# Two transformer layers on one core: chunk maps stored by head, expert choice and y's squares moved, FFN1 and MLP interleaved

## Chip, cores, metric

One core of a Trainium2 chip. The metric is the time of one execution on the device in microseconds; all data are float32.

## The reference, cut to what matters

Two layers, each of the form x = x + attention(layernorm(x)) + ffn(layernorm(x)), on 4 sequences of 1024 tokens of width 128.

```python
# layer 0, attention: a delta rule over time, 16 heads of 8
S = S + b_t * (k_t[:, None] * (v_t - k_t @ S)[None, :]);  o_t = q_t @ S
# layer 0, ffn: one of 8 experts for each token, by the largest router probability
y = relu(norm(x) @ W1[e] + b1[e]) @ W2[e] + b2[e], times the probability
# layer 1, attention
x2, x1, v = split(short_conv(rmsnorm(u) @ in_proj.T))
y = ((long_conv(x1 * v, h) + x1 * v * D_skip) * x2) @ out_proj.T + u
out = y + (gelu(rmsnorm(y) @ l1.T) * (rmsnorm(y) @ l2.T)) @ l3.T        # the MLP
# layer 1, ffn: two of 8 experts, each a low-rank addition to a shared wi
inter = x @ wi.T + bi + (x @ A[e].T) @ B[e].T
out += (sum of the two top scores) * (relu(inter) @ wo.T + bo)  for each of the two e
```

## The kernel before

The order of all work is written out by hand for each engine's queue (SP, VectorE = DVE, ScalarE = ACT, TensorE = PE, GpSimd = POOL); semaphores join the queues. Each queue runs its instructions in order. The 4096 tokens stand as 32 tiles (T) of 128, which most loops take in 8 strips (NS = 8) of 4 tiles, 512 columns (SC). The stages follow one another:

- **Delta rule** (to about 357 us). Each sequence is cut into 32 chunks (C) that run beside one another, one on each of 128 partitions (4 sequences x 32 chunks). After 32 steps each chunk holds, for each of 16 heads, a map of its state (128 numbers: 64 of a matrix and 64 of own values).
- **Chain of the chunks.** The maps have to be turned from (sequence, chunk) on partitions to (sequence, head) on partitions, through memory: SP writes them to `maps` in rows of a chunk (L278), waits, and reads them by head with 16 DMAs into `chainM` and `chainN` (L285, L288), in runs of 64 and of 32 numbers. DVE then goes through 30 steps of three instructions (L589 to L592) to get each chunk's starting state. SP writes these to `states` (L296) and reads them back by chunk (L300); DVE sorts them (L597, `states_sorted`), PE turns them (L1370).
- **FFN0** (`ffn0_tile`, PE L1323 to L1351) runs on PE, ACT and POOL (its scatters of y to memory, L1755) from 357 us on, beside the chain. PE's queue has 17 tiles (`STATES_AT` = 16), then the wait for `states_sorted`, then the 6 tiles left, strip by strip with `inter`. SP fetches the weights of tile 6 and later after the reads of the maps. ACT's `gate_out(j)` (L977) waits for the scatters of tile j - 2.
- **Long filter.** ACT, DVE and PE; DVE's scan (L734) and then nine times `conv_taps(0, m)` (L676), beside PE's convolutions (L1526, L1530). Behind it on DVE stands the expert choice of FFN1, 17 instructions in a chain (L740 to L757, `picks_ready`). Then PE turns y (`yT`, L1543) and DVE multiplies (L763), PE projects (L1551) and DVE adds the residual (L770, `y_ready`); between these adds DVE sums the squares (L773) that ACT makes (L1082), and ACT takes the root (L1085).
- **FFN1.** For each strip PE does `ranks` (L1564, L1569), `first_pick` (L1577, L1583), `second_pick` (L1590) and, one strip late, `down1` (L1599); DVE masks (`mask_ranks`, L785), ACT does 8 Relus (L1110) and weighs (`weigh`, L1120), POOL adds the two picks' hidden values (`add_hidden`, L1805, L1813). PE starts it when all of y and the picks are ready.
- **MLP.** DVE scales y (`scale_y`, L795), PE turns it (`turn_zm`, L1622), ACT copies it out (`take_zm`, L1141), PE does `mlp_hidden` (L1631, L1633), ACT the gelus (L1148), DVE their product (L805), PE `mlp_out` (L1642), DVE the last sum (`finish`, L812), SP sends it. PE starts it after `pe.wait_ge(s("ffn1_in"), NS + 1)`, that is after the last `weigh`. POOL then adds all of FFN1's output to x in one instruction (L1817) and y strip by strip (L1820).

## Time and profile before

| | |
|---|---|
| median of 3 runs | 856.06 us (853.72, 856.06, 860.81) |
| the profiled execution | 862.27 us |
| its span | 860.4 us |
| busy: PE, PEld, DVE, ACT, POOL | 742.8, 483.6, 532.6, 385.4, 404.5 us |
| mean granted clock of PE | 0.924 of full speed |

The span goes from the first to the last instruction of the profiled execution. PE is TensorE's matmuls, PEld its weight loads, which lie beside them. Times in the rows count from the start of the span. "Granted clock" is the share of TensorE's full clock (2.4 GHz) that it was given; 0.50 is 1.2 GHz. `state` in a row stands for the PSUM banks ps0 to ps3.

### The profile page before, as it was taken

What the parts mean: (1) busy time and instruction counts of PE and PEld (TensorE: products, weight loads), DVE (VectorE), ACT (ScalarE), POOL (GpSimd) and SP (SyncE); (2) the same over time, 40 slices, a digit from 0 to 9 for tenths busy, and PEclk for the clock granted to TensorE, in tenths of its full rate; (3) what the DMA queues carried; (4) which work ended last, traced back from release to release, by engine and by line L of the source; (5) the groups of instructions that cost most, each with busy time, mean ns of one, the idle gap of its engine ahead of it and who ended that gap; (6) DMA issues with size and microseconds to landing.
All of it is one profiled execution on the core that took longest, in us unless ns stands there. A gap on an engine that the chain in (4) does not pass through costs nothing.

```text
span 860.4 us, 9704 instructions
## 1 busy us (share of the span) xinstructions
PE 742.8 (86%) x3328; PEld 483.6 (56%) x3328; DVE 532.6 (62%) x824; ACT 385.4 (45%) x665; POOL 404.5 (47%) x333
## 2 busy tenths in 40 slices
PE   3997998889998777799799975769977999996998
PEld 1653454444554434578689844448764556563565
DVE  7459989999999999239544557863784010105342
ACT  1523534344552423478635328545425555553331
POOL 1116497557997989835512361331043423346200
PEclk9989999999999999999979857886989999998999
DMA  8000002004000102995340041000000000000001
GB/s 314 1 0 1 0 2 98 1 1 157 17 19 10 64 13 57 186 185 162 111 149 2 1 152 26 1 0 1 1 1 1 0 1 1 1 1 1 24 24 49
DMA packets 31997, 39.45 MB, mean 46 GB/s; under 512 B 19208, under 2 KB 25224, under 8 KB 31504
## 3 DMA queue, kind: packets, MB, share of 16 engines
q1 hardware_dynamic: 29456, 34.63, 14.7%
q0 software_dynamic: 2496, 4.24, 1.6%
q8 instruction: 25, 0.41, 0.2%
q14 instruction: 20, 0.16, 0.1%
HBM read 30.92 MB, written 11.91 MB: 50 GB/s over the span
## 4 chain that ended last, share of the span: by engine, by line
PE 49%; DVE 35%; issue 7%; POOL 3%; SPq 2%; DMA 2%; ACT 2%; DVEq 0%; ACTq 0%; POOLq 0%; PEldq 0%
DVE ps L548 6%; DVE tK L555 6%; DVE tK L541 5%; PE ps L1383 4%; PE state L1254 4%; PE ps L1185 3%; PE ps L1599 3%; PE state L1583 3%; PE state L1577 3%; PE state L1590 3%; PE state L1642 3%; DVE pred L589 2%; PE ps L1633 2%; PE state L1332 2%; PE state L1631 2%
## 5 line engine op out<-in xcount | busy, mean ns | idle before, releaser
L1725 POOL TENSOR_TENSOR tI<-tJ,tDE 128x512 f32<-128x512 f32 x128 | 161.3, 1293 | 69.6 <-ACT tJ L909 69.1
L1254 PE MATMUL state<-tK,fx 128*128 128x512 f32 x256 | 134.0, 648 | 39.4 <-DVE tK L555 39.0
L909 ACT ACTIVATE tJ<-state 128x1024 f32<-128x1024 f32 x64 | 65.4, 1023 | 125.2 <-DVE tK L541 122.1
L1254 PEld LDWEIGHTS state<-tK,fx 128*128 128x128 f32 x256 | 48.2, 202 | 106.4 <-DVE tK L555 64.3
L1185 PE MATMUL ps<-tC,wt 128*128 128x512 f32 x192 | 94.4, 612 | 1.2 <-ACT tC L879 0.8
L541 DVE TENSOR_TENSOR tK<-state,tFG 128x1024 f32<-128x1024 f32 x62 | 75.2, 1213 | 13.1 <-PE state L1254 12.6
L548 DVE TENSOR_REDUCE ps<-tK 128x128 f32<-128x1024 f32 x64 | 78.3, 1224 | 1.1
L555 DVE TENSOR_TENSOR tK<-tFG,ps 128x1024 f32<-128x1024 f32 x64 | 77.7, 1215 | 1.1
L1805 POOL TENSOR_TENSOR tK<-tJ 128x512 f32<-128x512 f32 x28 | 34.6, 1268 | 80.0 <-PE ps L1599 65.8
L1268 PEld LDWEIGHTS ps<-fx,tI 128*128 128x128 f32 x512 | 57.8, 141 | 18.9 <-issue 16.4
L1268 PE MATMUL ps<-fx,tI 128*128 128x128 f32 x512 | 61.2, 273 | 2.0 <-ACT tFG L914 2.0
L785 DVE TENSOR_TENSOR stage<-ps,tK 128x512 f32<-128x512 f32 x8 | 5.5, 691 | 88.9 <-PE ps L1569 88.9
L1185 PEld LDWEIGHTS ps<-tC,wt 128*128 128x128 f32 x192 | 35.9, 199 | 38.3 <-issue 36.4
L1755 POOL DMA_INDIRECT y<-tC,tBH x32 | 32.3, 1010 | 46.7 <-ACT tC L977 41.8
L1110 ACT ACTIVATE tJ<-state,wt 128x512 f32<-128x512 f32 x64 | 44.0, 688 | 20.7 <-PE state L1583 15.2
L853 ACT ACTIVATE stage<-ps,biasq 128x512 f32<-128x512 f32 x24 | 16.4, 687 | 50.1 <-PE ps L1185 50.1
L1383 PEld LDWEIGHTS ps<-tFG,tDE 128*128 128x128 f32 x256 | 34.3, 219 | 1.5 <-issue 1.5
L1712 POOL DMA_INDIRECT xs<-tBH,slot x32 | 31.7, 990 | 7.4 <-issue 6.9
L1383 PE MATMUL ps<-tFG,tDE 128*128 128x32 f32 x256 | 34.6, 304 | 0.0
L795 DVE TENSOR_TENSOR stage<-tFG,small 128x512 f32 (+1 forms) x8 | 14.6, 1830 | 29.4 <-PEq L1647 29.3
L1755 POOL DMA_INDIRECT y<-tC x14 | 15.6, 1114 | 35.3 <-ACT tC L977 33.2
L625 DVE TENSOR_TENSOR tFG<-ps,tFG 128x512 f32<-128x512 f32 x8 | 9.6, 1204 | 34.2 <-PE ps L1383 34.2
(270 smaller groups left out, 1496.9 us busy)
## 6 DMA issues: line engine op xcount, KB each, us to landing
tBH<-experts SPq DMA_DIRECT2D x12, 514.5 KB, 5.4
tDE<-experts SPq DMA_DIRECT2D x11, 514.5 KB, 5.3
xs<-blank SPq DMA_DIRECT2D x1, 2990.0 KB, 16.1
...
tA<-x SPq DMA_DIRECT2D x1, 2048.0 KB, 7.7
tBH<-y SPq DMA_DIRECT2D x1, 2048.0 KB, 7.6
...
```

Source lines behind the costliest of these rows:

```text
L541: v.tensor_tensor(half(k_prod, hf), half(state if t else seed, hf), over_j(k_tm[:, t * P + hf * 64:t * P + (hf + 1) * 64]), ALU.mult).then ...
L548: link(v.tensor_reduce(pred_of(hf), half(k_prod, hf), AX.X, ALU.add))
L555: v.tensor_tensor(half(outer, hf), over_j(kb_tm[:, t * P + hf * 64:t * P + (hf + 1) * 64]), pred_of(hf).unsqueeze(3).broadcast_to([P, H // ...
L909: a.activation(copies[t % 2][:, hf * HALF:(hf + 1) * HALF], state[:, hf * HALF:(hf + 1) * HALF], ACT.Copy).then_inc(s(f"state_copied{hf}"), 1)
L1110: a.activation(tJ[:, c:c + SC], ps[f][:], ACT.Relu, bias=V["bi"][:, f:f + 1]).then_inc(s("h1_ready"), 1)
L1185: last = t_.matmul(ps[5 + n if g < 2 else 5][:], lhsT=fold0[:, tap * 3 * P + n * P:tap * 3 * P + (n + 1) * P], rhs=tC[:, g * SC + tap * P: ...
L1254: last = t_.matmul(state[:, c:c + SC], lhsT=F["nident"], rhs=outer[:, c:c + SC], start=False, stop=True, skip_group_check=True)
L1268: last = t_.matmul(ps[7][:, n * P:(n + 1) * P], lhsT=by_k[t % 2][:, k, n, :], rhs=ident, is_transpose=True, start=k == 0, stop=k == HD - 1)
L1383: last = t_.matmul(ps[6 + u][:, k * T:(k + 1) * T], lhsT=wide[u][:, k * P:(k + 1) * P], rhs=qmt[:, n * ST + a + b * C, :], start=True, sto ...
L1725: last = g.tensor_tensor(out, half(copies[t % 2], hf)[:, :, n * HD:(n + 1) * HD, :], q.unsqueeze(2).broadcast_to([P, H // 2, HD, HD]), ALU ...
L1755: g.indirect_dma_start(y0_d, bass.IndirectOffsetOnAxis(ap=tile_rows(j, n).bitcast(mybir.dt.uint32)[:, P:P + 1], axis=0), y_tile[j % 2][:, ...
L1805: g.tensor_tensor(to[:, f * SC:(f + 1) * SC], tJ[:, f * SC:(f + 1) * SC], tJ[:, (FS + f) * SC:(FS + f + 1) * SC], ALU.add).then_inc(s("hsu ...
```

## The change

It has four parts. (1) `maps` is stored by head: 4 DMAs write it, one for each sequence, in runs of 128 numbers; 2 DMAs read it, each into 64 partitions, with one run of 4096 numbers (16 KB) for each partition. Both halves read all of a head's numbers, and two copies on DVE take each half's own values out; the chain's other tiles move from tJ to tI. (2) The expert choice is cut up: 9 of its instructions stand ahead of DVE's scan, the other 8 between `conv_taps(0, 1)` and `conv_taps(0, 5)`. (3) ACT's squares of y stand behind `spread_picks(0)`, DVE's sums of them behind `mask_ranks(0)`, the root on ACT behind strip 2 of FFN1, the reciprocal on DVE behind strip 4; PE no longer waits for all of y and the picks ahead of FFN1, but `first_pick(0)` waits for a bank's strip of y each time. (4) PE puts `turn_zm(0)` and `mlp_hidden(0)` ahead of and between the last two `down1`, the last of which writes bank ps0 in place of ps4; gelus go to tI; the MLP's loops are written out; POOL adds y and FFN1's output strip by strip during FFN1.

```diff
@@ -226,10 +226,13 @@
-chainN, chainS, chainM = tJ[:, 0:1024], tJ[:, 1024:2048], tJ[:, 2048:4096]
+chain_in, chainN, chainS = tJ, tI[:, 0:1024], tI[:, 1024:2048]
+def down_bank(i):
+    return ps[4][:] if i < NS - 1 else ps[0]
@@ -275,18 +278,14 @@
         sp.wait_ge(s(f"state_copied{hf}"), T)
-    sp.dma_start(maps_d.rearrange("b c h n -> (b c) h n"),
-                 last_copy.rearrange("p (h n) -> p h n", h=H)).then_inc(maps_out, 16)
-    sp.wait_ge(maps_out, 16)
+    for b in range(B):
+        sp.dma_start(maps_d[b].rearrange("h c n -> c h n"),
+                     last_copy[b * C:(b + 1) * C, :].rearrange("p (h n) -> p h n", h=H)).then_inc(maps_out, 16)
+    sp.wait_ge(maps_out, 16 * B)
     sp.wait_ge(s("out_summed"), T)
     for half in range(2):
-        for b in range(B):
-            p0 = half * 64 + b * H
-            sp.dma_start(chainM[p0:p0 + H, :].rearrange("h (c n) -> h c n", c=C),
-                         maps_d[b][:, :, 0:64].rearrange("c h n -> h c n")).then_inc(maps_in, 16)
-            n0 = 64 + half * 32
-            sp.dma_start(chainN[p0:p0 + H, :].rearrange("h (c n) -> h c n", c=C),
-                         maps_d[b][:, :, n0:n0 + 32].rearrange("c h n -> h c n")).then_inc(maps_in, 16)
+        sp.dma_start(chain_in[half * B * H:(half + 1) * B * H, :],
+                     maps_d.rearrange("b h c n -> (b h) (c n)")).then_inc(maps_in, 16)
     for j in range(WB, STATES_AT + 1):
@@ -578,14 +577,20 @@
-    dve.wait_ge(maps_in, 16 * 4 * B)
+    dve.wait_ge(maps_in, 16 * 2)
     v.memset(chainS[:, 0:32], 0.0)
+    for n in range(2):
+        own = slice(n * B * H, (n + 1) * B * H)
+        v.tensor_copy(chainN[own].rearrange("p (c n) -> p c n", c=C),
+                      chain_in[own].rearrange("p (c n) -> p c n", c=C)[:, :, 64 + 32 * n:96 + 32 * n]
+                      ).then_inc(s("own_values"), 1)
+    dve.wait_ge(s("own_values"), 2)
     v.tensor_copy(chainS[:, 32:64], chainN[:, 0:32]).then_inc(s("chained"), 1)
...
         nxt = chainS[:, (c + 1) * 32:(c + 2) * 32]
-        mc = chainM[:, c * 64:(c + 1) * 64].rearrange("p (j k) -> p k j", k=HD)
+        mc = chain_in[:, c * J * HD:c * J * HD + 64].rearrange("p (j k) -> p k j", k=HD)
         link(v.tensor_tensor(chain_prod, prev.unsqueeze(2).broadcast_to([P, HD // 2, HD, HD]),
@@ -727,6 +732,25 @@
+    weight, second = small[:, 6 * T:7 * T], small[:, 7 * T:8 * T]
+    def pick_best(best, pick):
+        link(v.tensor_reduce(best, prob, AX.X, ALU.max))
+        link(v.tensor_tensor(pick, prob, over_e(best), ALU.is_equal))
+        link(v.tensor_tensor(pick, pick, desc, ALU.mult))
+    def keep_first(pick):
+        link(v.tensor_reduce(top, pick, AX.X, ALU.max))
+        link(v.tensor_tensor(pick, pick, over_e(top), ALU.is_equal))
+    dve.wait_ge(s("exp_ready"), 2)
+    link(v.tensor_reduce(top, prob, AX.X, ALU.add))
+    link(v.reciprocal(top, top))
+    link(v.tensor_tensor(prob, prob, over_e(top), ALU.mult))
+    pick_best(weight, one)
+    keep_first(one)
+    link(v.scalar_tensor_tensor(out=prob, in0=one, scalar=-4.0, in1=prob, op0=ALU.mult, op1=ALU.add))
     dve.wait_ge(s("filters_ready"), 1)
@@ -735,26 +759,16 @@
     for m in range(NS + 1):
+        if m == 2:
+            pick_best(second, two)
+        elif m == 3:
+            keep_first(two)
+        elif m == 4:
+            link(v.tensor_tensor(two, two, one, ALU.subtract))
+        elif m == 5:
+            link(v.tensor_tensor(weight, weight, second, ALU.add))
+            v.tensor_scalar(V["bo1"], V["bo1"], 2.0, None, ALU.mult).then_inc(s("picks_ready"), 1)
         conv_taps(0, m, x2T, [ps[0], ps[1], ps[4][:]])
-    dve.wait_ge(s("exp_ready"), 2)
-    link(v.tensor_reduce(top, prob, AX.X, ALU.add))
-    link(v.reciprocal(top, top))
-    link(v.tensor_tensor(prob, prob, over_e(top), ALU.mult))
-    for n, pick in ((0, one), (1, two)):
-        best = small[:, (6 + n) * T:(7 + n) * T]
-        link(v.tensor_reduce(best, prob, AX.X, ALU.max))
-        link(v.tensor_tensor(pick, prob, over_e(best), ALU.is_equal))
-        link(v.tensor_tensor(pick, pick, desc, ALU.mult))
-        link(v.tensor_reduce(top, pick, AX.X, ALU.max))
-        link(v.tensor_tensor(pick, pick, over_e(top), ALU.is_equal))
-        if n == 0:
-            link(v.scalar_tensor_tensor(out=prob, in0=pick, scalar=-4.0, in1=prob, op0=ALU.mult, op1=ALU.add))
-    link(v.tensor_tensor(two, two, one, ALU.subtract))
-    weight = small[:, 6 * T:7 * T]
-    link(v.tensor_tensor(weight, weight, small[:, 7 * T:8 * T], ALU.add))
-    v.tensor_scalar(V["bo1"], V["bo1"], 2.0, None, ALU.mult).then_inc(s("picks_ready"), 1)
@@ -763,18 +777,10 @@
     ms = small[:, 8 * T:9 * T]
-    for i in range(NS + 1):
-        if i < NS:
-            dve.wait_ge(s("yo_done"), i + 1)
-            y = tG[:, i * SC:(i + 1) * SC]
-            v.tensor_tensor(y, ps[i % 4][:], y, ALU.add).then_inc(s("y_ready"), 1)
-        if i >= 1:
-            dve.wait_ge(s("y_squared"), i)
-            v.tensor_reduce(ms[:, (i - 1) * ST:i * ST],
-                            tDE[:, (i - 1) * SC:i * SC].rearrange("p (t n) -> p t n", t=ST),
-                            AX.X, ALU.add).then_inc(s("ms_ready"), 1)
-    dve.wait_ge(s("rms_ready"), 1)
-    link(v.reciprocal(ms, ms))
+    for i in range(NS):
+        dve.wait_ge(s("yo_done"), i + 1)
+        y = tG[:, i * SC:(i + 1) * SC]
+        v.tensor_tensor(y, ps[i % 4][:], y, ALU.add).then_inc(s("y_ready"), 1)
@@ -787,14 +793,23 @@
         mask_ranks(i, i % 2)
+        if i == 0:
+            for j in range(NS):
+                dve.wait_ge(s("y_squared"), j + 1)
+                v.tensor_reduce(ms[:, j * ST:(j + 1) * ST],
+                                tDE[:, j * SC:(j + 1) * SC].rearrange("p (t n) -> p t n", t=ST),
+                                AX.X, ALU.add).then_inc(s("ms_ready"), 1)
+        elif i == 4:
+            dve.wait_ge(s("rms_ready"), 1)
+            link(v.reciprocal(ms, ms))
     def scale_y(i, u):
+        if i < 2:
+            dve.wait_ge(s("h1_done"), 2 * FS * (NS - 1))
         dve.wait_ge(s("zm_turned"), i + 1)
-        dve.wait_ge(s("y1_done"), NS + 1)
@@ -802,13 +817,13 @@
-            v.tensor_tensor(tK[0:FT, c:c + SC], tJ[0:FT, c:c + SC],
+            v.tensor_tensor(tK[0:FT, c:c + SC], tI[0:FT, c:c + SC],
@@ -816,11 +831,10 @@
     gate_hidden(0, 0)
-    with dve.Fori(0, NS // 2 - 1) as m:
-        for u in range(2):
-            scale_y(2 * m + u + 2, u)
-            gate_hidden(2 * m + u + 1, 1 - u)
-            finish(2 * m + u)
+    for i in range(NS - 2):
+        scale_y(i + 2, i % 2)
+        gate_hidden(i + 1, 1 - i % 2)
+        finish(i)
     gate_hidden(NS - 1, 1)
@@ -1077,17 +1091,10 @@
             start_taps(0, k + 2, x2T, [ps[0], ps[1], ps[4][:]])
-    for i in range(NS):
-        act.wait_ge(s("y_ready"), i + 1)
-        a.activation(tDE[:, i * SC:(i + 1) * SC], tG[:, i * SC:(i + 1) * SC],
-                     ACT.Square).then_inc(s("y_squared"), 1)
-    act.wait_ge(s("ms_ready"), NS)
-    a.activation(small[:, 8 * T:9 * T], small[:, 8 * T:9 * T], ACT.Sqrt, bias=eps6,
-                 scale=1.0 / P).then_inc(s("rms_ready"), 1)
     act.sem_inc(s("h1_ready"), FS)
     act.sem_inc(s("axs_ready"), 1)
-    act.wait_ge(s("picks_ready"), 1)
+    act.sem_inc(s("pick_turned"), 1)
+    act.sem_inc(s("axm_ready"), 1)
@@ -1117,13 +1124,20 @@
         for j in range(ST):
-            last = a.activation(tB[:, i * SC + j * P:i * SC + (j + 1) * P], ps[4][:, j * P:(j + 1) * P], ACT.Copy,
+            last = a.activation(tB[:, i * SC + j * P:i * SC + (j + 1) * P], down_bank(i)[:, j * P:(j + 1) * P], ACT.Copy,
                                 scale=weight[:, i * ST + j:i * ST + j + 1])
...
-    act.sem_inc(s("pick_turned"), 1)
-    act.sem_inc(s("axm_ready"), 1)
+    def square_y(i):
+        act.wait_ge(s("y_ready"), i + 1)
+        a.activation(tDE[:, i * SC:(i + 1) * SC], tG[:, i * SC:(i + 1) * SC],
+                     ACT.Square).then_inc(s("y_squared"), 1)
+    act.wait_ge(s("picks_ready"), 1)
+    act.wait_ge(s("yT_done"), NS)
     spread_picks(0)
+    for i in range(NS):
+        square_y(i)
     take_ranks(0)
@@ -1133,8 +1147,10 @@
         hidden1(i, 1)
-    weigh(NS - 2)
-    weigh(NS - 1)
+        if i == 2:
+            act.wait_ge(s("ms_ready"), NS)
+            a.activation(small[:, 8 * T:9 * T], small[:, 8 * T:9 * T], ACT.Sqrt, bias=eps6,
+                         scale=1.0 / P).then_inc(s("rms_ready"), 1)
@@ -1145,17 +1161,17 @@
-            a.activation(tJ[0:FT, c:c + SC], ps[2 + f][0:FT, :],
+            a.activation(tI[0:FT, c:c + SC], ps[2 + f][0:FT, :],
...
     take_zm(0, 0)
-    with act.Fori(0, NS // 2 - 1) as m:
-        for u in range(2):
-            gelus(2 * m + u, u)
-            take_zm(2 * m + u + 1, 1 - u)
-    gelus(NS - 2, 0)
-    take_zm(NS - 1, 1)
-    gelus(NS - 1, 1)
+    weigh(NS - 2)
+    for i in range(NS):
+        gelus(i, i % 2)
+        if i == 0:
+            weigh(NS - 1)
+        if i + 1 < NS:
+            take_zm(i + 1, (i + 1) % 2)
@@ -1554,8 +1570,6 @@
     pe.sem_inc(s("y1_done"), 1)
-    pe.wait_ge(s("y_ready"), NS)
-    pe.wait_ge(s("picks_ready"), 1)
@@ -1573,6 +1587,8 @@
         for f in range(FS):
+            if i == 0:
+                pe.wait_ge(s("y_ready"), NS - FS + f + 1)
             pe.wait_ge(s("h1_ready"), i * 2 * FS + f + 1)
@@ -1594,7 +1610,7 @@
         for j in range(ST):
-            o = ps[4][:, j * P:(j + 1) * P]
+            o = down_bank(i)[:, j * P:(j + 1) * P]
             for f in range(FS):
@@ -1609,15 +1625,10 @@
     second_pick(NS - 1, 1)
-    down1(NS - 2, tK)
-    down1(NS - 1, tJ)
-    pe.wait_ge(s("h1_ready"), NS * 2 * FS + FS)
...
         pe.wait_ge(s("zmT_ready"), i + 1)
-        pe.sem_inc(s("waits_apart"), 1)
         for j in range(ST):
@@ -1628,6 +1639,8 @@
             pe.wait_ge(s("gated_ready"), i * 3 + f + 1)
+            if i == 0 and f == 2:
+                pe.wait_ge(s("ffn1_in"), NS)
             t_.matmul(ps[2 + f][0:FT, :], lhsT=V["l1T"][:, f * FT:(f + 1) * FT], rhs=zmT,
@@ -1643,20 +1656,22 @@
-    pe.wait_ge(s("ffn1_in"), NS + 1)
     pe.sem_inc(s("zm_turned"), 2)
     pe.sem_inc(s("zmT_ready"), 1)
+    pe.wait_ge(s("h1_ready"), NS * 2 * FS + FS)
     turn_zm(0, 0)
+    down1(NS - 2, tK)
     mlp_hidden(0, 0)
+    down1(NS - 1, tJ)
     turn_zm(1, 1)
-    with pe.Fori(0, NS // 2 - 1) as m:
-        for u in range(2):
-            mlp_hidden(2 * m + u + 1, 1 - u)
-            turn_zm(2 * m + u + 2, u)
-            mlp_out(2 * m + u, u)
-    mlp_hidden(NS - 1, 1)
-    mlp_out(NS - 2, 0)
-    mlp_out(NS - 1, 1)
+    for i in range(NS):
+        if i + 1 < NS:
+            mlp_hidden(i + 1, (i + 1) % 2)
+        if i + 2 < NS:
+            turn_zm(i + 2, i % 2)
+        if i == 0:
+            pe.wait_ge(s("ffn1_in"), NS + 1)
+        mlp_out(i, i % 2)
@@ -1805,20 +1820,30 @@
+    def add_y(i):
+        pool.wait_ge(s("y_ready"), i + 1)
+        xi = tA[:, i * SC:(i + 1) * SC]
+        link(g.tensor_tensor(xi, xi, tG[:, i * SC:(i + 1) * SC], ALU.add))
+    def add_ffn1(i):
+        pool.wait_ge(s("ffn1_in"), i + 2)
+        xi = tA[:, i * SC:(i + 1) * SC]
+        g.tensor_tensor(xi, xi, tB[:, i * SC:(i + 1) * SC], ALU.add).then_inc(s("residual_ready"), 1)
     for i in range(NS - 1):
         add_hidden(i, tK)
+        add_y(i)
+        if i >= 3:
+            add_ffn1(i - 3)
...
                         tJ[:, (FS + f) * SC:(FS + f + 1) * SC], ALU.add).then_inc(s("hsum_ready"), 1)
-    pool.wait_ge(s("ffn1_in"), NS + 1)
-    link(g.tensor_tensor(tA[:], tA[:], tB[:], ALU.add))
-    for i in range(NS):
-        pool.wait_ge(s("y_ready"), i + 1)
-        g.tensor_tensor(tA[:, i * SC:(i + 1) * SC], tA[:, i * SC:(i + 1) * SC],
-                        tG[:, i * SC:(i + 1) * SC], ALU.add).then_inc(s("residual_ready"), 1)
+    add_y(NS - 1)
+    for i in range(NS - 4, NS):
+        add_ffn1(i)
@@ -1904,7 +1929,7 @@
-    maps = nc.dram_tensor("maps", (B, C, H, J * HD), mybir.dt.float32, kind="Internal").ap()
+    maps = nc.dram_tensor("maps", (B, H, C, J * HD), mybir.dt.float32, kind="Internal").ap()
```

## Rows read from the trace of the kernel before

**Rows 1.** Chain that ended last, 345 to 445 us: start, us, what.

```profile
356.82 0.33 SPq L285
...
372.04 7.68 DMA tJ<-maps
```

**Rows 2.** Timeline of PE, 350 to 445 us; last column: idle before, and its releaser.

```profile
382.12 1.99 PE L1332 MATMUL state<-tC,tBH 128*128 128x256 f32 x8 [1.42 <-ACT tC L954]
...
430.77 1.97 PE L1370 MATMUL ps<-fx,tK 128*128 128x128 f32 x8 [5.54 <-DVE tK L597]
...
436.52 0.38 PE L1323 MATMUL state<-fx,tC 128*128 128x128 f32 x2
```

**Rows 3.** Timeline of ACT, the same stretch.

```profile
379.53 0.63 ACT L977 ACTIVATE tC<-ps,tBH 128x128 f32<-128x128 f32 x2 [2.55 <-DMA y<-tC,tBH]
```

**Rows 4.** Timeline of SP's queue, 372 to 445 us: DMA issues.

```profile
420.32 4.37 SPq L296 DMA_DIRECT2D states<-tJ  x8
```

**Rows 5.** DMA issues of the whole span: KB of each, us from issue to landing.

```profile
tBH<-y SPq DMA_DIRECT2D x1, 2048.0 KB, 7.6
...
maps<-tJ SPq DMA_DIRECT2D x1, 1024.0 KB, 3.8
```

**Rows 6.** Timelines of ACT, DVE and PE, 575 to 662 us.

```profile
598.30 0.42 ACT L1069 ACTIVATE gates<-gates 128x256 f32<-128x256 f32 x1
...
603.36 4.99 DVE L734 TENSOR_TENSOR_SCAN tFG<-stage,ps 128x512 f32<-128x512 f32 x4 [10.19 <-PE ps L1508]
...
620.22 0.35 DVE L676 SCALAR_TENSOR_TENSOR tI<-state,wt,tI 128x128 f32<-128x128 f32 x1 [0.83 <-ACT tI L1043]
...
628.80 2.06 PE L1543 MATMUL ps<-fx,tDE 128*128 128x128 f32 x16 [0.69 <-ACT tDE L1077]
```

**Rows 7.** Chain that ended last, 560 to 662 us.

```profile
627.53 0.48 DVE tI L676
...
635.07 0.69 DVE tI L763
...
642.81 0.59 DVE small L773
...
651.86 2.04 PE ps L1564 x2
...
655.23 3.43 PE state L1577 x8
...
658.66 0.86 PE ps L1564 x2
```

**Rows 8.** Timelines of ACT and POOL within one FFN1 tile.

```profile
698.51 1.14 ACT L1120 ACTIVATE tBH<-ps,small 128x128 f32<-128x128 f32 x4 [2.88 <-PE ps L1599]
...
698.56 4.95 POOL L1805 TENSOR_TENSOR tK<-tJ 128x512 f32<-128x512 f32 x4 [10.67 <-PE ps L1599]
```

**Rows 9.** Chain that ended last, 755 us to the end.

```profile
771.21 3.59 PE ps L1599 x32
...
781.72 9.33 DVE stage L795
...
791.18 1.06 PE state L1622 x4
...
804.06 0.86 PE state L1631 x2
...
809.22 0.44 PE state L1622 x4
...
809.65 2.68 PE state L1642 x24
```

**Rows 10.** Timelines of POOL and DVE, 736 us to the end.

```profile
781.11 9.38 POOL L1817 TENSOR_TENSOR tA<-tA,tBH 128x4096 f32<-128x4096 f32 x1 [6.73 <-ACT tBH L1120]
...
792.75 1.19 DVE L795 TENSOR_TENSOR stage<-tFG,small 128x512 f32 x1
```

**Rows 11.** Busy time by window: PE, PEld, DVE, ACT, POOL, granted clock (PEclk), DMA share, GB/s.

```profile
636.00:638.00 2.00, 2.00 (x10) 2.00 (x10) 2.00 (x4) 0.00 (x0) 2.00 (x1) 0.50 0.00 0
```

More of the change, by code:

```diff
@@ L810, in finish @@
                 dve.wait_ge(s("residual_ready"), i + 1)
-                xi = tA[:, ds(i * SC, SC)]
+                xi = tA[:, i * SC:(i + 1) * SC]
                 v.tensor_tensor(xi, xi, ps[0][:], ALU.add).then_inc(s("result_ready"), 1)
```

5 lines of the change are left out of this document (3 added, 2 removed).

## The prediction

> **What bounds the kernel now.** I read the page's shares and slices, then the chain of waits in order of time, then the timelines of the stretches that the diff touches. No engine binds the whole span; PE is the bound wherever it isn't kept waiting. So I look for the places where PE stands still, or runs at the lower granted clock after a standstill, and ask who was late. The diff touches three such places.
>
> First, the states. SP's first read of the maps is issued at 356.82; the last of 16 is issued at 372.04 and lands 7.68 later, at 379.72 [rows 1]: 22.9 us for 8192 short runs. DVE's chain runs until SP can write the states at 420.32 [rows 4], so it takes 40.6; from there to the first PE instruction that uses them, at 430.77, are 10.45 more. PE had waited 5.54, so it had finished tile 16 of FFN0 at 425.23 [rows 2]. There is also a smaller stall of 1.42 at 380.7, behind ACT [rows 2], where ACT's `gate_out` had waited 2.55 for a scatter of y that went out during the reads [rows 3].
>
> Second, the way from the filter into FFN1. The last `conv_taps` ends at 628.01; the 17 instructions of the expert choice end at 635.07, where DVE multiplies the first turned strip [rows 7], though PE had begun to turn strips at 628.80 [rows 6]. After that pause PE's clock is 0.50 [rows 11]. Each add of y then shares DVE with a sum of squares of 0.59. FFN1 starts at 651.86, again at the low clock: its first pair of matmuls takes 2.04, the same pair 0.86 a strip later. The first wi matmul starts at 655.23 [rows 7].
>
> Third, the border of FFN1 and MLP. PE ends `second_pick(7)` at 771.21 and starts `mlp_hidden(2)`, from where the loop is regular, at 804.06 [rows 9]: 32.85 us. In between stands `scale_y(1)` with 9.33 on the chain [rows 9], a DVE instruction with two SBUF inputs that ends when POOL's single add of 9.38 does [rows 10].
>
> **The change, part by part.** *States.* The reads are again issued when the outputs are summed, near 357.2. Moved bytes rise from 1.5 to 2 MB, but as 128 runs of 16 KB. The nearest row is the read of y0, 128 partitions and 2 MB: 7.6 [rows 5]. So they land at 364.8. The write was one DMA of 3.8 [rows 5], ahead of the reads by 4.9; now it is four DMAs with 2048 runs of 512 B. Bounds: no later than now, or, at the rate of the short reads (22.9 / 8192 a run), 5.7, with issues about 2 us late at most. The two copies of 64x1024 on DVE are in no row; a DVE add of 128x512 takes 0.69 [rows 7], so at twice the elements 1.4 each is a high bound and 0.7 a low one: 1.5 to 2.8 for both. The chain itself keeps its instructions: 364.8 + 1.5 + 40.6 = 407, the states are usable at 417.3. PE comes to that wait at 425.23, or at 423.8 if the small stall goes (the reads are over before the first scatter). So there are 6.5 us to spare, and even all the high bounds (2 + 1.3) leave 3. What is late next is PE itself, with FFN0.
>
> The Trainium skill speaks against two reads of 64 partitions (SBUF — State Buffer, "Door 1: The DMA port swizzle" and "Can I just issue two DMAs to hit both halves?"): partitions 0 to 63 reach half of the SBUF ports, 1 MiB into them was measured at 196 GB/s, and two such DMAs run one after the other. By that, an estimate from the page, the reads take 10.7 us and not 7.6, and the reserve is 3.4 and not 6.5; the sum would be the same, but rival 1 comes nearer. No run here shows it yet.
>
> What PE saves: before, from 425.23 to the start of tile 18 at 436.52 are 11.3 us [rows 2], with 8 transposes and 8 matmuls of 256 columns in them. At the full clock these take 2 x 0.44 [rows 9] and about 1.8 (1.99 with overlap, rows 2): 2.7. 11.3 - 2.7 = 8.6, and 1.4 for the small stall: **10.0**. SP's queue: the fetches of experts 6 to 16 stand behind fewer issues, and the wait for the chain is passed at about 407, when the fetch of expert 16 is out. The states' DMAs now meet scatters of y; what that can cost is the 1.4 again.
>
> *Expert choice.* Its 17 instructions take 7.06 in all, some 0.45 each. Nine go ahead of the scan: the Exp ends at 598.72, nine take 4.0, and the scan starts at 603.36 when PE's chunks are done [rows 6]: hidden with 0.6 to spare. The other eight: three of them ahead of `conv_taps(0, 2)` are 1.37, two 0.91, one 0.45, two 0.45. DVE idles 0.83 in each of these steps, waiting for ACT [rows 6], so the first delays DVE by 0.5, the second keeps it there, and by m = 4 it is made up; PE needs the banks over a microsecond later. Cost nothing; without that cover, 3.0.
>
> *y.* PE turns a strip in 0.52 (2.06 / 4), so DVE can multiply from 629.4, at 0.69 a strip [rows 7]; PE, held by DVE from strip 4 on only by fractions, has turned all at 632.8. It then projects: 16 matmuls of 128x128 took 3.59 [rows 9], 4 of them 0.9, eight strips 7.2: 640.0. DVE only adds y now, faster than PE. PE goes on with `ranks(0)` at 640.0, its picks having been spread by ACT at 634; 0.86 and 0.87 later, at the full clock as PE has had no pause, the wi matmuls start: 641.7. ACT's squares are done 0.7 after the last y, at 641.3; `take_ranks(0)` and the mask (0.6 + 1.3) end at 643.3, before the LoRA matmuls at 645.1. 655.23 - 641.7 = **13.5**. DVE's eight sums (4.7) stand behind the first mask; the next mask is wanted a strip, 15.6 us, later. The root needs a table load and itself, 1.6, on ACT behind strip 2, where ACT waits 2.88 for `down1` [rows 8]. POOL's two adds a strip are 2.5 in an idle time of 10.67 [rows 8]. All three cost nothing. POOL's 16 us for the bias move ahead, to 628 to 644; the DVE instructions beside them take one SBUF input, and such ones weren't held before.
>
> *Border.* From 771.21: `scale_y(0)` starts when PE's increment comes, with POOL adding strip 7 beside it; such a one took 1.19 among POOL's short adds [rows 10]. PE starts to turn at 772.7. Then 0.44 + 3.59 (`down1(6)`) + 5.16 (`mlp_hidden(0)`, six of 0.86) + 3.59 (`down1(7)`) + 0.44 = 785.9. The next wait: ACT must weigh strip 7 (1.14) and copy zm (0.70), to 787.6, so PE waits 1.7. Then 5.16 + 0.44 + 2.68 = 795.9 where it was 804.06 [rows 9]: **8.2**. New waits: `mlp_hidden(0)`, third part, for `weigh(6)`, which ends 1.2 after `down1(6)` and is wanted 3.4 after it; POOL's last adds end about 789, the first `finish` needs them at 796. Both waits for PE (1.5, 1.7) are shorter than the pauses after which the clock fell.
>
> Sum: 10.0 + 13.5 + 8.2 = 31.7. The profiled execution, 862.27, becomes 830.6. It lies 6.2 above the median of the runs; the stalls stand in each execution, so I take the same from the median: 856.06 - 31.7 = **824.4**.
>
> **The rivals.** *1. The states stay late.* If the new reads land more than 6.5 after 364.8, PE waits again. For: the port rule takes half of that reserve; the write of maps in four parts is in no row. Against: it takes both and more. If they took the old 22.9, nothing of the 10 would be left: 834.4. Chance 8%.
>
> *2. A new wait at the border or the entry to FFN1 turns into a pause long enough for the clock.* For: `scale_y` against POOL's queue of adds back to back. The Trainium skill says (SBUF — State Buffer, "Who interferes with whom") that whichever starts first holds the shared port for its whole instruction; by that rule `scale_y` can wait a whole POOL instruction each time. The rows have such a hold at 9.33 and at 1.19. Price: of 8.2, about 5 are lost: 829.5. Against: POOL's instructions are short there now. Chance 9%.
>
> *3. The clock falls otherwise.* Low-clock stretches also occur without a pause, in the stage after the states (the clock line of the page's slices), and my sum keeps them as they are. Fewer of them would give about 6 more: 818, 8%; more of them 6 less: 830.5, 8%.
>
> *4. Slower than before.* One mechanism: FFN1 and MLP run with almost no pause for 190 us, and their full clock came each time after a pause. A low clock doubles the work (2.04 against 0.86). If it holds for over 32 us of full-clock work there, nothing is left, and from 41 us on the kernel is over 1% slower; at 50 us: 874. Against: within FFN1 PE was never idle before either, and the chain has its matmuls at the short duration throughout. Chance 2%. *5. The parts don't do what they say* (a semaphore keeps the old order at `picks_ready` or the maps), about 845: 2%, within 1% of before for 1.
>
> **How the numbers follow.** Forecast 63%, 821 to 828; the rivals as above. A measurement of this kernel can tell about 1% from no change. The range takes in the fewer low-clock stretches and rivals 2 and 3: 816 to 833. Faster by over 1% (under 847.5) 0.96, within 1% 0.02, slower 0.02.
>
> **What would show it.** Two reads of maps that land before 371, and no PE wait in front of the transposes of the states (L1370); DVE's scan still starting at once after PE's chunks; PE's turning of y with no gap of 5; wi matmuls some 14 us after the last convolution instead of 27; between the last `second_pick` and `mlp_hidden(2)` 24.7 us and not 32.9, with no DVE instruction over 2 us. The prediction is wrong if PE still waits for states, if the clock row shows 0.50 in FFN1, or if the scan starts late.

## The result, and the profile after

| | before | after |
|---|---|---|
| median of the runs, us | 858.27 (853.72 to 860.81, 4) | 829.47 (823.17 to 832.22, 4) |
| ratio, 95% interval | | 0.9644, 0.9599 to 0.9689 |
| profiled execution: time, span | 862.27, 860.4 | 828.68, 826.9 |
| mean granted clock | 0.924 | 0.936 |

The medians take in every execution; the ratios here and below leave out those more than 1.5% above the fastest of their kernel, and run 4's profile is of such a one. The change is faster by 3.6%. 824.4 was forecast, with 816 to 833 as the range: 829.47 lies inside the range, but outside the 821 to 828 that the forecast held most likely. Of the 5.1 us between them 2.2 are the starting point (856.06 was the median of three executions, 858.27 is that of four), and 2.9 are a smaller saving (28.8 and not 31.7). A second comparison on another chip gave 827.18 against 857.63, ratio 0.9621 (0.9577 to 0.9665).

I split the span at six marks on TensorE that both kernels have, and read each mark's time in both timelines. FFN0 starts where its first rows are turned; tile 18 is the first behind the transposes of the states.

| stretch | before | after | saved | forecast |
|---|---|---|---|---|
| start to the first row turn of FFN0 | 356.58 | 354.51 | 2.07 | 0 |
| to tile 18 | 79.94 | 70.88 | 9.06 | 10.0 |
| to the first transposition of yT | 192.28 | 192.25 | 0.03 | 0 |
| to the first projection matmul | 10.48 | 3.85 | 6.63 | } 13.5 |
| to the first wi matmul | 15.78 | 8.88 | 6.90 | } |
| to the end of `second_pick(7)` | 116.15 | 116.15 | 0 | 0 |
| to the end of TensorE | 85.82 | 77.02 | 8.80 | 8.2 |

Each column is one profile. The first 2.07 are no work of the change: the delta-rule stage ends between 352.5 and 360.5 in the profiles below, with the same code. The three parts sum to 31.4 where 31.7 were forecast.

**States.** Timelines of SP's queue, DVE and PE of the changed kernel (start, us, engine, line; in brackets the idle time before and who ended it):

```profile
349.88 3.12 SPq L282 DMA_DIRECT2D maps<-tJ  x4
356.31 1.14 SPq L287 DMA_DIRECT2D tJ<-maps  x2
369.15 0.09 DVE L581 MEMSET tI<- 128x32 f32 x1 [21.49 <-DMA tJ<-maps]
369.16 1.37 DVE L584 COPY tI<-tJ 64x1024 f32<-64x1024 f32 x2
...
421.97 1.09 PE L1386 MATMUL ps<-fx,tK 128*128 128x128 f32 x8 [0.63 <-DVE tK L602]
423.59 1.75 PE L1348 MATMUL state<-tC,tDE 128*128 128x256 f32 x7 [0.52 <-issue]
...
425.39 0.38 PE L1339 MATMUL state<-fx,tC 128*128 128x128 f32 x2
```

The reads landed 12.84 after their issue, not 7.6: before it was 22.9 [rows 1]. PE's wait of 5.54 [rows 2] is 0.63; the reserve of 6.5 is gone. The DMA engines were taken for 0.87 of the time and moved 193 GB/s (columns as in [rows 11]):

```profile
356.00:364.00 8.00, 6.83 (x34) 5.78 (x33) 0.00 (x0) 4.86 (x12) 5.33 (x1) 1.00 0.87 193
```

**Filter to FFN1.** DVE, then PE:

```profile
591.14 0.42 DVE L752 SCALAR_TENSOR_TENSOR gates<-gates 128x256 f32<-128x256 f32 x1
592.21 4.99 DVE L758 TENSOR_TENSOR_SCAN tFG<-stage,ps 128x512 f32<-128x512 f32 x4 [0.65 <-PE ps L1524]
...
590.97 3.71 PE L1524 MATMUL ps<-tK,tFG 128*64 128x128 f32 x64
...
617.64 4.01 PE L1559 MATMUL ps<-fx,tDE 128*128 128x128 f32 x32 [0.69 <-ACT tDE L1091]
621.49 7.31 PE L1567 MATMUL state<-wt,tI 128*128 128x128 f32 x64
```

PE in the kernel before, in the same place:

```profile
635.81 3.68 PE L1543 MATMUL ps<-fx,tDE 128*128 128x128 f32 x16 [4.95 <-DVE tI L763]
639.28 8.15 PE L1551 MATMUL state<-wt,tI 128*128 128x128 f32 x64
651.86 2.04 PE L1564 MATMUL ps<-tC,wt 128*128 128x512 f32 x2 [4.42 <-ACTq L1125]
```

The ninth instruction of the choice ends 0.65 before PE's chunks let the scan start: the 0.6 of the forecast. Then PE turns y in one go (4.01 for 32 transposes, no gap), projects in 7.31, and its clock is 1.00 where it was 0.50 [rows 11], the lower of its two levels (1.2 GHz). Before, PE stood still twice here, for 4.95 and for 4.42.

**Border.** PE and DVE:

```profile
747.29 0.66 PE L1633 MATMUL state<-fx,stage 128*128 128x128 f32 x4 [0.78 <-ACT tJ L1117]
...
762.05 1.11 PE L1644 MATMUL state<-stage,wt 128*112 128x512 f32 x2 [1.37 <-ACT stage L1157]
...
744.02 1.29 DVE L810 TENSOR_TENSOR stage<-tFG,small 128x512 f32<-128x512 f32 x2 [16.92 <-PE state L1606]
```

The staging (`scale_y`) of 9.33 that ended with GpSimd's add [rows 9, 10] is 1.29 for two. It ends at 745.31, ahead of the end of `second_pick(7)` (746.52), so PE's first wait here, 0.78, is not for the staging but for ACT's last Relu (L1117); the second is 1.37 for ACT's copy of zm (L1157). 1.5 and 1.7 were forecast, and `mlp_hidden(2)` starts 24.05 after `second_pick(7)` (24.7 forecast, 32.85 before).

### The profile page after: what moved, and what is told of

Same layout as the page of the kernel before. It is cut to its first block, busy times and chain, and to the rows that moved or that the text cites. A ratio compares the mean times of both kernels' runs of the same rounds, so it can differ in the third digit from the quotient of the medians.

```text
span 826.9 us, 9595 instructions
## 1 busy us (share of the span) xinstructions
PE 730.9 (88%) x3328; PEld 476.8 (58%) x3328; DVE 522.5 (63%) x826; ACT 382.2 (46%) x663; POOL 404.8 (49%) x340
## 4 chain that ended last, share of the span: by engine, by line
PE 52%; DVE 33%; issue 6%; DMA 3%; POOL 3%; ACT 1%; SPq 1%; DVEq 0%; POOLq 0%; ACTq 0%
DVE ps L547 6%; DVE tK L554 6%; DVE tK L540 5%; PE ps L1201 5%; PE ps L1399 4%; PE state L1270 4%; PE state L1606 3%; PE state L1599 3%; PE state L1593 3%; PE ps L1615 3%; PE state L1655 3%; PE ps L1646 2%; DVE pred L594 2%; PE state L1644 2%; PE state L1348 2%
## 5 line engine op out<-in xcount | busy, mean ns | idle before, releaser
L1270 PE MATMUL state<-tK,fx 128*128 128x512 f32 x256 | 130.1, 632 | 38.8 <-DVE tK L554 38.3
L1201 PE MATMUL ps<-tC,wt 128*128 128x512 f32 x192 | 98.4, 634 | 1.2 <-ACT tC L893 0.8
L540 DVE TENSOR_TENSOR tK<-state,tFG 128x1024 f32<-128x1024 f32 x62 | 75.3, 1215 | 11.8 <-PE state L1270 11.4
L1117 ACT ACTIVATE tJ<-state,wt 128x512 f32<-128x512 f32 x64 | 44.0, 687 | 20.7 <-PE state L1599 15.2
L820 DVE TENSOR_TENSOR tK<-tI,ps 112x512 f32<-112x512 f32 x24 | 16.4, 687 | 34.3 <-PE ps L1646 24.9
```

The lines of the kernel that those rows point to most:

```text
L540: v.tensor_tensor(half(k_prod, hf), half(state if t else seed, hf), over_j(k_tm[:, t * P + hf * 64:t * P + (hf + 1) * 64]), ALU.mult).then ...
L1117: a.activation(tJ[:, c:c + SC], ps[f][:], ACT.Relu, bias=V["bi"][:, f:f + 1]).then_inc(s("h1_ready"), 1)
L1201: last = t_.matmul(ps[5 + n if g < 2 else 5][:], lhsT=fold0[:, tap * 3 * P + n * P:tap * 3 * P + (n + 1) * P], rhs=tC[:, g * SC + tap * P: ...
L1270: last = t_.matmul(state[:, c:c + SC], lhsT=F["nident"], rhs=outer[:, c:c + SC], start=False, stop=True, skip_group_check=True)
```

## The experiments

Each is an edit of the changed kernel, so a part that is taken back shows its price. The intervals of the timed ratios reach 3 to 8 us to each side; so the stretches of the table above carry the verdicts, each from one profile.

**1. Maps as before.** `maps` (B, C, H, ...) again, one write, 16 reads, no own copies:

```
-    sp.dma_start(chain_in[half * B * H:(half + 1) * B * H, :],
-                 maps_d.rearrange("b h c n -> (b h) (c n)"))          # x2
+    sp.dma_start(chainM[p0:p0 + H, :]..., maps_d[b][:, :, 0:64]...)    # x8
+    sp.dma_start(chainN[p0:p0 + H, :]..., maps_d[b][:, :, n0:n0 + 32]...)  # x8
```

> The changed kernel with the chain maps stored and read as before (2 KB and 1 KB pieces, sixteen reads). If the earlier states are worth what the stage ledger says, the start of tile 18 of the first FFN moves back by 8 to 10 us and so does the end: about 838 us, ratio to the kernel before 0.973 to 0.978, and TensorE waits about 5.5 us for the sorted states again. Rival (the two kernels differ there by something else, such as the delta-rule stage, and the states were hidden anyway): under 3 us longer than the changed kernel, no wait above 3 us.

Ratio 0.9723 (0.9667 to 0.978), median 835.61. DVE's chain, then PE:

```profile
376.48 0.09 DVE L585 MEMSET tJ<- 128x32 f32 x1 [25.79 <-DMA tJ<-maps]
...
427.36 1.97 PE L1384 MATMUL ps<-fx,tK 128*128 128x128 f32 x8 [3.00 <-DVE tK L600]
429.40 3.75 PE L1346 MATMUL state<-tC,tDE 128*128 128x256 f32 x8
```

PE busy, PEclk, DMA share and GB/s, here (429 to 433) and in the changed kernel (421 to 426):

```profile
429.00:433.00 4.00, 3.93 (x11) 0.50 0.99 390
421.00:426.00 5.00, 3.85 (x23) 1.00 0.94 330
```

This time the old reads took 18.7 (357.76 to 376.48), PE waited 3.00, and to tile 18 went 75.44: 4.6 more than after, half of what I expected, but 4.5 less than before in its own profile. The old form's reads vary, 22.9 and 18.7 in two profiles. Of the 4.6, 2.4 are the longer wait (3.00 and not 0.63), and the rest comes from the clock: behind the wait, 8 matmuls of 256 columns take 3.75; they take 1.89 at the full clock. The granted clock is 0.50 here and 1.00 after the change.

**2. Expert choice as before.**

```
             for m in range(NS + 1):
-                if m == 2: pick_best(second, two)
-                ...
                 conv_taps(0, m, x2T, [ps[0], ps[1], ps[4][:]])
+            dve.wait_ge(s("exp_ready"), 2)
+            ...                                      # all 17 instructions
```

> The changed kernel with all 17 instructions of the expert choice behind the filter's last taps, as before; squares stay beside FFN1. If the choice was on the path, the first multiplication of yT by the last taps on VectorE starts about 5.5 us later and the first wi matmul 5.5 to 8 us later (the upper end if TensorE's granted clock falls while it waits): about 835 us. Rival (TensorE's own work between the filter and FFN1 fills the time, so that only the squares' removal counted): under 2 us.

Ratio 0.975 (0.9687 to 0.9813), median 837.11. PE in its profile:

```profile
625.55 3.67 PE L1555 MATMUL ps<-fx,tDE 128*128 128x128 f32 x16 [4.96 <-DVE tI L773]
629.02 8.11 PE L1563 MATMUL state<-wt,tI 128*128 128x128 f32 x64
```

From the first yT to the first wi matmul 20.17 against 12.73: **7.4**. PE stands 4.96 and then runs 16 transposes in 3.67, which take 2.06 at the full clock. The 7.4 lies within the expected 5.5 to 8.

**3. Squares, sums and root as before.** On VectorE each add of y is followed by the sum of the strip before, on ScalarE the squares and the root stand ahead of `spread_picks(0)`, and:

```
             pe.sem_inc(s("y1_done"), 1)
+            pe.wait_ge(s("y_ready"), NS)
+            pe.wait_ge(s("picks_ready"), 1)
```

> The changed kernel with the squares of y, their sums and the root back ahead of FFN1, and TensorE waiting for all of y and the picks there. My ledger of the entry leaves 5 to 6 us to them (13.5 in all, less the 8 of the choice): about 834 us. Rival (the squares now sit on ScalarE in the same place in either kernel, ahead of the hidden layer, so that moving them within the entry gives nothing): within 2 us.

Ratio 0.9785 (0.9716 to 0.9855), median 842.87. PE:

```profile
637.70 1.12 PE L1578 MATMUL ps<-tC,wt 128*128 128x512 f32 x2 [3.06 <-DVE tFG L784]
641.03 1.97 PE L1583 MATMUL ps<-fx,tDE 128*128 128x128 f32 x8 [2.21 <-ACT tDE L1101]
642.79 5.15 PE L1593 MATMUL state<-tC,tBH 128*128 128x512 f32 x8
```

To the first wi matmul 6.6 more, and that stretch of FFN1 1.55 more, as the low clock now reaches into it (5.15 for 8 matmuls; 3.60 in the next strip): **8.1**, above the 5 to 6 that I expected. So each of the two, alone, costs more than half: 7.4 + 8.1 = 15.5, and both together, in the kernel before, 13.5. In part that is because PE's waits sum to 9.37 there (4.95, 4.42) and to 10.23 in these two runs (4.96; 3.06, 2.21); the rest must lie in the work at the low clock behind them, which I haven't split further. Its time lies higher still for reasons outside of the part: 5.66 in the delta-rule stage alone.

**4. Border as before**, on all four engines:

```
-            turn_zm(0, 0)
             down1(NS - 2, tK)
-            mlp_hidden(0, 0)
             down1(NS - 1, tJ)
+            turn_zm(0, 0)
+            mlp_hidden(0, 0)
             turn_zm(1, 1)
...
+            pool.wait_ge(s("ffn1_in"), NS + 1)
+            link(g.tensor_tensor(tA[:], tA[:], tB[:], ALU.add))
```

> The changed kernel with the border of FFN1 and MLP as before: both last down products first, one bank, gelus beside the hidden sums, all of GpSimd's residual adds after the last weighing, hardware loops. From the ledger 8.8 us: about 838 us, TensorE waits above 3 us between the last second pick and the second mlp_hidden. Rival (GpSimd's long adds beside VectorE's staging were the cost of before, and those alone): also 8 to 9 us here, but then the next run, which keeps the adds in pieces and takes only the order back, costs under 3.

Ratio 0.9688 (0.9616 to 0.976), median 834.62. DVE, then PE:

```profile
764.01 9.93 DVE L809 TENSOR_TENSOR stage<-tFG,small 128x512 f32<-128x512 f32 x2 [29.32 <-PEq L1667]
...
764.85 0.63 PE L1642 MATMUL state<-fx,stage 128*128 128x128 f32 x4 [2.10 <-DVE stage L809]
```

DVE's two stagings take 9.93, PE waits 1.23, 2.10, 0.78, 0.73 and 0.86, where I had expected waits above 3, and from `second_pick(7)` to the end go 82.95: 5.9 more than after, not 8.8. This profile's lengths carry less than those of the other runs.

**5. Order as before, but GpSimd's adds in pieces as changed.**

```
-            link(g.tensor_tensor(tA[:], tA[:], tB[:], ALU.add))      # against run 4
+                add_y(i)
+                if i >= 3:
+                    add_ffn1(i - 3)
```

> The changed kernel with the order of before at the border (both last down products first, gelus in the old place, loops), but GpSimd's residual adds kept in pieces as changed. With the whole border taken back, the run before this one took 5.93 us more from the last second pick to the end (82.95 against 77.02), with two staging operations of VectorE at 9.93 us for the pair while GpSimd's add of 9.38 us ran. If the long adds beside the staging are the main cost: the pair falls to under 3 us and the stretch from the last second pick to the end is 78 to 80 us. Rival (the order is the cost, TensorE waits there for ScalarE's weighing and the turn whoever holds the port): 82 to 83 us again.

Ratio 0.9713 (0.9637 to 0.9788), median 835.26. DVE, then PE:

```profile
750.44 2.36 DVE L809 TENSOR_TENSOR stage<-tFG,small 128x512 f32<-128x512 f32 x2 [29.31 <-PEq L1667]
...
745.35 3.84 PE L1618 MATMUL ps<-tBH,tJ 128*128 128x128 f32 x32 [1.23 <-ACT tBH L1127]
751.28 0.63 PE L1642 MATMUL state<-fx,stage 128*128 128x128 f32 x4 [2.10 <-DVE stage L809]
752.69 1.70 PE L1651 MATMUL state<-stage,wt 128*112 128x512 f32 x2 [0.78 <-ACT stage L1160]
754.18 1.91 PE L1653 MATMUL ps<-stage,wt 128*112 128x512 f32 x2
```

The staging falls from 9.93 to 2.36 as expected, and yet the stretch is 82.02: **5.0** over the changed kernel. So the order is the main cost, and the first theory is wrong: the waits of 1.23, 2.10 and 0.78 don't depend on the long add, and a low clock follows them here (two matmuls in 1.91, 1.02 at the full one) as in run 4. In the kernel before, the clock held through those three; it fell behind a fourth wait, of 2.42 for the staging beside the long add, and from `mlp_hidden(1)` to the end went 63.93 where runs 4 and 5 have 61.5. PE of the kernel before, and its window of 792 to 799 (columns as in run 1):

```profile
781.95 0.63 PE L1622 MATMUL state<-fx,stage 128*128 128x128 f32 x4 [2.10 <-DVE stage L795]
...
791.18 1.05 PE L1622 MATMUL state<-fx,stage 128*128 128x128 f32 x4 [2.42 <-DVE stage L795]
793.10 2.04 PE L1631 MATMUL state<-stage,wt 128*112 128x512 f32 x2 [0.86 <-ACT stage L1141]
...
792.00:799.00 7.00, 6.13 (x10) 0.57 0.01 2
```

So the long add is worth 3.8 between the profile of before and run 5 (85.82, 82.02), most of it by where the clock falls. Beside run 4, which has the same border code as the kernel before, it would be 0.9, but run 4's lengths carry less; nor do the medians show a gain of run 5 over run 4 (835.26, 834.62). What the add is worth in most executions is not shown.

**6. All 17 of the choice ahead of the scan.**

```
+            pick_best(second, two)
+            keep_first(two)
+            ...
             dve.wait_ge(s("filters_ready"), 1)
```

> The changed kernel with all 17 instructions of the expert choice ahead of the scans. I forecast that the nine placed there are free with 0.6 us to spare, and the eight further ones then delay the scans by 2.4 to 3.0 us: the first transposition of yT starts 2 to 3 us later against the start of the filter's stage, all else unchanged. Rival (TensorE's chunk products or the taps, not the scans, end last there): under 1 us.

Ratio 0.9687 (0.9625 to 0.9749), median 836.39. DVE, PE, and the clock of 597 to 609 (PE busy, PEclk, DMA share, GB/s):

```profile
598.24 4.98 DVE L763 TENSOR_TENSOR_SCAN tFG<-stage,ps 128x512 f32<-128x512 f32 x4
...
593.63 3.71 PE L1520 MATMUL ps<-tK,tFG 128*64 128x128 f32 x64
...
597.00:609.00 12.00, 7.75 (x29) 0.72 0.00 1
```

The scan starts 4.61 after PE's first chunk product, 1.24 after the change: 3.4 late. From that product to the first yT go 32.55 against 26.67: **5.9**, since PE, without work for 4.25, goes on at the lower clock, 0.72 on average where the changed kernel has 1.00. "Without that cover, 3.0" was half of the price. But the nine ahead of it are free, as forecast: in run 2, which has none ahead, the scan starts 1.21 after the first chunk product, and in the changed kernel 1.24.

**7. One read for all 128 partitions.** The 64 rows doubled by a leading step of 0:

```
+    sp.dma_start(chain_in[:], maps_d.rearrange("b h c n -> (b h) (c n)")
+                 .unsqueeze(0).broadcast_to([2, B * H, C * J * HD])).then_inc(maps_in, 16)
```

> The changed kernel with the two map reads of 64 partitions each replaced by one read that fills all 128 partitions from the same rows (the DRAM rows are read twice by it, too). If the two halves of partitions are what made the reads 12.2 us where 7.6 us was forecast from the 2 MB read of y, this one takes 7.5 to 9 us from issue to landing, the chain on VectorE starts about 4 us earlier against the last state copy and TensorE waits for nothing at tile 18 (70 us from the first row turn to tile 18, against 70.9 to 74.3 with two reads). Rival (2 MB that come from a tensor just written, or beside other traffic, take 12 us in any shape): 11.5 to 13.5 us, and no change.

Ratio 1.0078 (1.0042 to 1.0114), median 868.93, and neither theory: 47.7 us, PE idle for 26.46.

```profile
407.21 0.09 DVE L580 MEMSET tI<- 128x32 f32 x1 [56.55 <-DMA tJ<-maps]
...
408.48 3.75 PE L1347 MATMUL state<-tC,tBH 128*128 128x256 f32 x8 [26.46 <-DMA tBH<-experts]
...
396.00:407.00 11.00, 0.00 (x0) 0.00 (x0) 0.00 (x0) 0.00 (x0) 0.00 (x0) 0.50 0.12 53
```

The DMA share of 396 to 407 is 0.12, at 53 GB/s. The experts' fetch queued behind it. The Trainium skill has this case (DMA: Bandwidth & Descriptors, "Rules for kernel authors"): the slowest dimension of the access pattern sets how many engines a DMA gets, and a leading zero-stride broadcast of c copies confines it to at most c. The trace agrees: 0.12 is two of 16.

**8. Experts fetched only when the maps have landed.**

```
+            sp.wait_ge(maps_in, 16 * 2)
             for j in range(WB, STATES_AT + 1):
                 fetch_expert(j)
```

> The changed kernel with the next experts fetched only after the map reads have landed. In the profile the fetches begin 7.8 us after the reads were issued and the reads land 5 us later. If they share the engines' time, the reads land 1.5 to 3 us earlier without them; if the reads alone need their 12 us, nothing changes (within 0.7 us). TensorE should not wait for the experts in either case.

Ratio 0.9655 (0.96 to 0.971), median 832.85. The reads took 12.71 and the stretch to tile 18 70.95, where the changed kernel has 12.84 and 70.88. The fetches are not the cause.

**9. One read, the doubling innermost.**

```
+    sp.dma_start(chain_in[:], maps_d.rearrange("b h c n -> (b h) (c n)")
+                 .unsqueeze(1).broadcast_to([B * H, 2, C * J * HD])).then_inc(maps_in, 16)
...
+    v.tensor_scalar(own3, chain3[:, :, 64:96], even, None, ALU.mult)
+    v.scalar_tensor_tensor(out=own3, in0=chain3[:, :, 96:128], scalar=odd, in1=own3,
+                           op0=ALU.mult, op1=ALU.add)
```

> The changed kernel with one map read that fills all 128 partitions, as the read that took 47.7 us did, but with the doubling of each row innermost: row (b, h) goes to partitions 2n and 2n+1, so 64 rows lie ahead of the doubling where that read had 2. VectorE picks each partition's own half of the value columns with two instructions over 128 partitions in place of two copies over 64, and the states leave in four DMAs in place of eight. If the read of 47.7 us was slow because only two of the 16 engines got work (2 MB at 43.9 GB/s; its outermost dimension was 2), this one is not. If 64 partitions at a time made the changed kernel's reads 12.7 to 14.0 us, this one takes 7.5 to 9 us, TensorE waits for nothing at tile 18 and the stretch from the first row turn to tile 18 is about 70 us, 1 to 4 less than with two reads. Rival (16 KB rows just written to DRAM take this long in any shape): 12 to 14 us again, and 71 to 74 us for the stretch. Rival (a doubled source is slow as such): above 20 us.

Ratio 0.967 (0.9593 to 0.9747), median 828.03. SP's queue, DVE, PE:

```profile
357.72 0.63 SPq L286 DMA_DIRECT2D tJ<-maps  x1
366.66 0.09 DVE L583 MEMSET tI<- 128x32 f32 x1 [17.34 <-DMA tJ<-maps]
...
422.57 1.04 PE L1388 MATMUL ps<-fx,tK 128*128 128x128 f32 x8
...
358.00:366.00 8.00, 6.83 (x35) 5.72 (x34) 0.00 (x0) 5.47 (x13) 4.73 (x1) 1.00 0.68 264
```

The same 2 MB to the same tile, out of the same fresh DRAM rows, land in 8.94, at 264 GB/s with the engines taken for 0.68 of the time. PE doesn't wait for the states at all, and to tile 18 go **69.28**. The version with both improvements (run 11) reads in the same form, in 9.44. So the form of the reads, two of 64 partitions each, is the cause. Run 9 also makes one DMA of two, and two DMAs over 128 partitions each, with half of the columns, were not run; that it is the partitions and not the number is argued. For it speaks that at the start of the changed kernel's span, where SP issues eight DMAs back to back, the engines move 418 GB/s from 5 to 10.

**10. Another order at the border.** ScalarE likewise: weigh 6, zm 0, weigh 7, zm 1, then the gelus.

```
-            turn_zm(0, 0)
             down1(NS - 2, tK)
-            mlp_hidden(0, 0)
+            turn_zm(0, 0)
             down1(NS - 1, tJ)
             turn_zm(1, 1)
+            mlp_hidden(0, 0)
```

> The changed kernel with another order at the border: TensorE does the last down products with the first two turns between them (down 6, turn 0, down 7, turn 1) and then mlp_hidden(0) and (1); ScalarE does weighing 6, zm 0, weighing 7, zm 1, and then the gelus. In the changed kernel TensorE waits 0.78 us for the last sums and 1.37 us before mlp_hidden(1). If each of those waits is covered by the work now ahead of it, the stretch from the last second pick to the end falls from 77.02 to 74.5 to 75.3 us and the time by some 2 us. Rival (the gelus, now all behind the weighings, hold up the gating and mlp_out(0)): 77 us or more.

Ratio 0.966 (0.9563 to 0.9757), median 829.39. From `second_pick(7)` to the end 75.44, 1.6 less and just above the expected 74.5 to 75.3; the wait of 1.37 is gone, that of 0.78 stays:

```profile
750.40 3.84 PE L1615 MATMUL ps<-tBH,tK 128*128 128x128 f32 x32 [0.78 <-ACT tJ L1117]
```

**11 and 12. Both improvements together, and the changed kernel as its control, on one chip.**

> The changed kernel with the single map read (rows doubled innermost, own value columns picked by parity) and the border's new order together. By stage lengths: 69.3 us from the first row turn to tile 18 where the changed kernel's profiles had 70.9 to 74.3, and 75.4 us from the last second pick to the end where it had 77.0: 3 to 6 us less than the changed kernel in a profile, 2.5 to 5 in the medians, 823 to 827 us. Rival (the stage between tile 18 and the filter, 186.8 to 194.2 us in runs of the same code, takes back what starts earlier): within 1.5 us of the changed kernel.

> The changed kernel itself once more, on the chip of the best version, as its control: a ratio to the kernel before of 0.960 to 0.969, and again 9 us or so for the entry and 77.0 us from the last second pick to the end. From the first row turn to tile 18 I expect 71 to 74.5 us: 71 where TensorE waits under 1 us for the states, 3 more where it waits 2 us and its clock falls behind that.

| | median | ratio | to tile 18 | last stretch |
|---|---|---|---|---|
| both | 824.89 (820.37 to 827.84, 6) | 0.9598 (0.9554 to 0.9643) | 69.27 | 75.45 |
| changed kernel | 827.18 (822.27 to 831.99, 6) | 0.9621 (0.9577 to 0.9665) | 71.54 | 77.03 |

The stretches give 2.27 + 1.58 = 3.9, the medians 2.3 (2.5 to 5 expected), and the intervals overlap: by time alone it isn't shown that the version with both beats the changed kernel, though it is the fastest measured.

The stretch to tile 18 in eight profiles with two reads (after and runs 2, 3, 5, 6, 8, 10, 12): 70.88, 71.75, 74.12, 72.38, 71.51, 70.95, 70.92, 71.54, mean 71.8, with reads of 12.7 to 14.0. PE's longest wait among them, 1.95, is that of run 3; only there the clock fell behind it, hence 74.12. (Run 4, left out, had 14.0, a wait of 2.16 and 74.34.) Tile 18 to the first yT, the same code but in run 6: 186.8 to 192.8, the first at a mean granted clock of 0.83 (run 5), the second at 0.79 (run 7). That stretch and the delta-rule stage (352.5 at 0.97, 360.5 at 0.94) make profiles of one kernel differ by some 5 us each.

## Why the prediction was right, step by step

*States, 10.0: right in kind, 9.06 in size, and with a false reserve.* The mis-sized term is the landing of the reads, 7.6 us, taken from the read of y0 [rows 5], which fills 128 partitions. (That read itself took 7.4 to 9.1 in the profiles here.) Two DMAs of 64 took 12.7 to 14.0; run 9, one DMA over 128, took 8.94. The estimate from the Trainium skill (SBUF — State Buffer, "Can I just issue two DMAs to hit both halves?"), 10.7, was nearer, if still 2.1 short of 12.84; its 196 GB/s for such a DMA agrees with the trace's 193 for 356 to 364. The write, 6.43 to the reads' issue where it was 4.86, came inside the bound of 2 us. With both, the reserve of 6.5 became a wait of 0.63. So one of the forecast's own signs of being wrong, that PE still waits for states, did appear, and the kernel stood at the edge of what it had called safe; that the sum held here is luck in part. Rival 1 came near: it asked for reads more than 6.5 behind 364.8. They landed at 369.15, which is 371.2 on the time axis of before (its delta-rule stage ends 2.07 later): 6.4 late. It didn't decide, as a wait of 0.63 is no 5.54. The 10.0 also stood on a profile with slow old reads: against those of run 1 only 3.7 are left (75.44 against the mean of 71.8). So the step "the stalls stand in each execution, so I take the same from the median" is not borne out: with the old reads this stretch was 4.5 shorter in run 1's profile than in that of before. That is part of why the medians differ by 28.8 and 30.45, not by the 33.6 of the profiles.

*The small stall of 1.42 goes*: yes; no ACT wait for y is left in that stretch.

*Expert choice, nothing*: nine hidden with 0.65 left, eight hidden between the taps (from the first chunk product to the first yT 26.67, and 26.65 in run 2, which has none there). The price without cover was mis-sized, 5.9 and not 3.0 for the eight of run 6: the lateness was right (3.4), the clock behind it was missing.

*Entry, 13.5*: 13.53. First wi matmul forecast at 641.7 on the old time axis, on which the changed kernel lies 11.16 ahead at the first yT: 641.53 measured. Runs 2 and 3 give what each part is worth alone, 7.4 and 8.1.

*Border, 8.2*: 8.80. Two waits of PE came, smaller. The first, 1.5, was forecast for a staging that would start only behind `second_pick(7)`; it was done by then, and PE waited 0.78 for ACT instead. The second, 1.7, is 1.4 by the forecast's own terms (772.7 + 0.44 + 3.59 + 5.16 + 3.59 = 785.5, then 1.14 and 0.70, against PE's 785.9); 1.37 was measured. The forecast didn't say what the order and the long add are worth each: by run 5, of the 8.8 the order is 5.0, and 3.8 are the long add and the clock behind its wait.

*Rivals 2, 4 and 5*: every part does what it says, there is no pause at the entry; in the changed kernel's profile PE's clock is 1.00 in each stretch from the entry on (617.6 to 630, 630 to 746, 746 to 764, 764 to 823), so 190 us of matmuls with almost no pause kept the full clock. The profile's clock line, 40 slices of the span:

```profile
PEclk9998999999999989999999955688799999999999
```

*Rival 3*: between these two profiles the stretch behind the states kept its low clock, 5 and 6 in the slices above, and gave or took nothing (192.28, 192.25). That is luck: in other runs with the same code there it took 186.8, and 5.5 us less is nearly the 6 that this rival was priced at.

The sum of the profiles, 31.4 against 31.7, was right by terms that erred in opposite directions: 0.9 too much, 0.6 too little. And taken back one part at a time it is less: 4.6 (run 1) and 5.9 (run 4), with the 13.5 of the entry 24.0. The 7.4 between are the longer stretch behind the slower old reads in the profile of before (4.5) and the place where its clock fell at the border (2.9). The medians' 28.8 and 30.45 lie between the two.
